# Adding the attention mask to the bias by accumulating transfers, with a new order of work and a written-out last element

### What is the reference?

```python
# stage 0: x (32,256,256): norm over the whole element, silu, matmul, norm, silu, matmul, residual
out = silu(scale * layer_norm(x) + shift) @ W_in + b_in
x   = silu(scale * layer_norm(out) + shift) @ W_out + b_out + x
# stage 1: attention with 16 heads of 16, then a feed-forward of 1024
x = ln(x) * (1 + scale) + shift
q, k, v = x @ Wq + bq, x @ Wk + bk, x @ Wv + bv
scores = einsum('bhqd,bhkd->bhqk', q / sqrt(16), k) + attention_bias
scores = where(src_mask, -inf, scores)
probs  = softmax(scores, axis=-1)
x = x + (ctx @ Wo + bo);  x = x + gelu2((ln(x) * g2 + beta2) @ W1 + b1) @ W2 + b2
# stage 2: one of 8 experts per element, 256 -> 1024 -> 256
h = gelu(x @ Wi[e] + bi[e]);  x = ln(h @ Wo[e] + bo[e] + x) * gamma[e] + beta[e]
# stage 3: finite differences with coefficient grids A (2) and B (3)
f_new = max(f + dt * (-grad(A f) + 0.5 * grad2(B f)), 0)
```

### What does the change do?

The sixteen GpSimd steps per element become four transfers that GpSimd starts, one for four heads, each with an accumulating write: the mask, now `mask * -1e38`, is read four times and added to the bias in place. GpSimd waits for each transfer at a later place of its own order. The queries are no longer negated and the logits step scales by -1 instead. `ident`, weights and the matmuls of a full iteration are the same. The orders of all five queues are new: among others the inverses of the first eight heads are spread earlier and turned right behind the transposes, the mask's load comes later, bank use changes, and ScalarE's work for head 7 moves into the next iteration. The last element's expert and stencil are functions of their own: the GpSimd products are made by VectorE, without the split of the terms into two parts, and four banks take the hidden parts.

```diff
         def logits(dve, h, r):
             return dve.tensor_tensor_reduce(out=probs[:, h % RING, r, :], in0=ST[h % HEADS_PER_GROUP][:, r, :],
-                                            in1=bias[...], scale=1.0, scalar=3.0e38,
+                                            in1=bias[...], scale=-1.0, scalar=3.0e38,
                                             op0=ALU.add, op1=ALU.min, accum_out=neg_max[:, h % 2, r, h:h + 1])
-        def mask_bias(pool, h):
-            t = bias[:, h // HEADS_PER_GROUP % BIAS_BUFFERS, h % HEADS_PER_GROUP, :, :]
-            return pool.tensor_tensor(out=t, in0=mask_far[:, :, :], in1=t, op=ALU.subtract)
+        def mask_bias(pool, g):
+            return pool.dma_start(bias[:, g % BIAS_BUFFERS, :, :, :], mask_far[:, :, :].rearrange("p (h c) n -> p h c n", h=1).to_broadcast([P, HEADS_PER_GROUP, CH, SEQ]),
+                                  accum_op=ALU.add)
+        def mask_settled(pool, added):
+            pool.inc_swdge_sem([added], [16], mode="sub")
+            return pool.drain()
```

GpSimd's new order in an iteration (conditions on the stage left out; `...` is the unchanged body of a step):

```diff
+ rsqrt (third root)
+ wait mask_added3; mask_settled; bias_masked
+ mask_far = mask_u8 * -1e38; wait bias_loaded0; mask_bias(pool, 0)
  x3_bias; rsqrt (first root); rsqrt (fifth root)
+ wait mask_added0; mask_settled; bias_masked
  f = y * gamma; f + beta; product K_MIXED; product K_SECOND; rsqrt (fourth root)
+ wait bias_loaded1; mask_bias(pool, 1)
  diff 0; product K_ROW; product K_RIGHT
+ wait mask_added1; mask_settled; bias_masked
  diff 0 - row
+ wait bias_loaded2; mask_bias(pool, 2)
  rsqrt (second root); product K_LEFT; x_bias; diff 1; x2_bias
+ wait mask_added2; mask_settled; bias_masked
  product K_MIDDLE
+ wait bias_loaded3; mask_bias(pool, 3)
  diff 1 - middle
- sixteen mask_bias(pool, h) between these steps
```

TensorE, around the end of one iteration and the start of the next:

```diff
             if attention is not None:
-                pe.wait_ge(act2_ready, 1)
-                row_major(pe, G[1], gate, w_out).then_inc(mm2_done, 1)
...
                 pe.wait_ge(exp_done, 12)
                 transposes(pe, ST[3], probs[:, 3, :, :]).then_inc(probsT_done, 1)
+                inverse_rows(pe, 0).then_inc(inv_rows_done, 1)
+                hidden_part(pe, G[0], w_ex1, x3T, 1).then_inc(ex1_done, 1)
                 pe.wait_ge(ex_hidden_ready, 1)
+                hidden_part(pe, G[1], w_ex1, x3T, 2).then_inc(ex1_done, 1)
...
+            if front is not None:
+                pe.wait_ge(act2_ready, 1)
+                row_major(pe, G[0], gate, w_out).then_inc(mm2_done, 1)
```

The last element on VectorE, cut to its core:

```diff
+        def vector_end(dve, b):
+            for r in range(CH):
+                dve.wait_ge(ex2_done, r + 1)
+                dve.tensor_tensor(out=y[:, r, :], in0=ST[1 + r][:, r, :], in1=x3_bias[:, r, :], op=ALU.add)
+                dve.bn_stats(out=statB6[:, 2, r, :], in_=y[:, r, :])
...
+            for r in range(CH):
+                dve.scalar_tensor_tensor(out=f[:, r, :], in0=y[:, r, :], scalar=rstdB[:, 2, r:r + 1], in1=ex_rows[:, 2, :], op0=ALU.mult, op1=ALU.add)
+            dve.drain()
+            product(dve, 2, K_SECOND).then_inc(end_second, 1)
+            product(dve, 0, K_MIXED)
+            product(dve, 1, K_ROW)
+            edge_products(dve)
...
+            for dst, k in ((gate, K_RIGHT), (half_w, K_LEFT), (h1, K_MIDDLE)):
+                dve.tensor_tensor(out=dst[:, :, :], in0=coef[:, k, :, :], in1=f[:, :, :], op=ALU.mult)
...
-            for i in range(BATCHES, BATCHES + STAGES - 1):
+            for i in range(BATCHES, BATCHES + STAGES - 2):
                 body(eng, *stages(i))
-    nc = _bacc.Bacc("TRN2", ..., dynamic_dma_scratch_size=1024)
+    nc = _bacc.Bacc("TRN2", ..., dynamic_dma_scratch_size=4096)
```

More of the change, by code:

```diff
@@ L474, in sync_body @@
                 sp.dma_start(w_ex2[:, :, :], d["L2_cond_Wo"][one, :, :].rearrange("a (c p) n -> p (a c) n", p=P)).then_inc(ex2_loaded, 16)
+            if front is not None:
+                sp.dma_start(x[:, :, :], chunked("x", front)).then_inc(x_loaded, 16)
+            if attention is not None:
+                sp.wait_ge(bias_free1, 1)
+                sp.dma_start(bias[:, 1, :, :, :], side("fside", attention, 3)).then_inc(bias_loaded3, 16)
+                settle(sp, bias_free1, 1)
             if last is not None:
@@ L481, in tensor_body @@
         def tensor_body(pe, front, attention, tail, last):
-            if attention is not None:
-                pe.wait_ge(act2_ready, 1)
-                row_major(pe, G[1], gate, w_out).then_inc(mm2_done, 1)
-                settle(pe, act2_ready, 1)
+            if last is not None:
+                pe.wait_ge(ex1_loaded, 16)
+                pe.wait_ge(x3T_ready, 1)
+                hidden_part(pe, G[1], w_ex1, x3T, 0).then_inc(ex1_done, 1)
+                settle(pe, x3T_ready, 1)
+                settle(pe, ex1_loaded, 16)
             if tail is not None:
@@ L522, in tensor_body @@
             if last is not None:
[L523 to L535, removed]
+                pe.wait_ge(ex_hidden_ready, 4)
             if attention is not None:
                 pe.wait_ge(xn_ready, 1)
-                transposes(pe, G[2], x0).then_inc(x1T_done, 1)
+                transposes(pe, G[0], x0).then_inc(x1T_done, 1)
                 settle(pe, xn_ready, 1)
             if last is not None:
-                pe.wait_ge(ex_hidden_ready, 3)
+                pe.wait_ge(ex_hidden_ready, 4)
                 output_part(pe, G[1], w_ex2, 0, 1)
-                settle(pe, ex_hidden_ready, 3)
+                settle(pe, ex_hidden_ready, 4)
                 output_part(pe, G[1], w_ex2, 1, 0)
+            if attention is not None:
+                pe.wait_ge(x1T_ready, 1)
+                feature_major(pe, G[0], w_k, x1T).then_inc(k_done, 1)
+                settle(pe, x1T_ready, 1)
+            if last is not None:
                 output_part(pe, G[1], w_ex2, 1, 1).then_inc(ex2_done, 1)
@@ L567, in tensor_body @@
                 settle(pe, exp_done, 16)
+            if front is not None:
+                pe.wait_ge(stats1_read, 1)
+            if attention is not None:
+                feature_major(pe, G[2], w_q, x1T).then_inc(q_done, 1)
+            if front is not None:
+                settle(pe, stats1_read, 1)
+            if tail is not None:
+                pe.wait_ge(attnT_ready, 1)
                 values(pe, 2)
@@ L706, in scalar_body @@
                 act.activation(probsT[:, 1, :, :], ST[1][:, :, :], ACT.Copy)
+            if last is not None:
+                act.wait_ge(ex1_done, 2)
+                gelu(act, G[0], ACT.Gelu, ex_cols, 1).then_inc(ex_hidden_ready, 1)
+            if tail is not None:
                 act.wait_ge(probsT_done, 11)
@@ L714, in scalar_body @@
                 act.wait_ge(ex1_done, 4)
-                gelu(act, G[2], ACT.Gelu, ex_cols, 3).then_inc(ex_hidden_ready, 1)
+                gelu(act, G[0], ACT.Gelu, ex_cols, 3).then_inc(ex_hidden_ready, 1)
                 settle(act, ex1_done, 4)
+            if tail is not None:
+                act.wait_ge(inv_rows_done, 1)
+                act.activation(inv_rows[:, :], C[:, 1, :], ACT.Copy).then_inc(inv_rows_ready, 1)
+            if attention is not None:
+                act.wait_ge(x1T_done, 1)
+                act.drain()
+                affine(act, x1T, G[0], cond[:, 4:4 + CH], cond[:, 6:6 + CH]).then_inc(x1T_ready_for_dve, 1)
+                act.drain().then_inc(x1T_ready, 1)
+                settle(act, x1T_done, 1)
             if tail is not None:
@@ L782, in scalar_body @@
                 exponential(act, 2, 1).then_inc(exp_done, 1)
+            if last is not None:
+                act.wait_ge(prod_second, 1)
+                act.activation(second_parts[:, 0, :, :], prod[:, 2, :, :], ACT.Copy)
+                settle(act, prod_second, 1)
+            if attention is not None:
                 act.wait_ge(logits_ready, 7)
@@ L787, in scalar_body @@
                 act.drain().then_inc(exp_done, 1)
+            if front is not None:
+                act.wait_ge(mm1_done, 1)
+                affine(act, h1, G[0], None, cols[:, C_BIN:C_BIN + CH]).then_inc(h1_ready, 1)
+                settle(act, mm1_done, 1)
             if tail is not None:
                 act.wait_ge(hT_done, 1)
-                affine(act, hT, G[0], cols[:, C_G2:C_G2 + CH], cols[:, C_BETA2:C_BETA2 + CH]).then_inc(hT_ready, 1)
+                affine(act, hT, G[2], cols[:, C_G2:C_G2 + CH], cols[:, C_BETA2:C_BETA2 + CH]).then_inc(hT_ready, 1)
                 settle(act, hT_done, 1)
@@ L811, in scalar_body @@
                 act.activation(probsT[:, 1, :, :], ST[1][:, :, :], ACT.Copy)
+            if tail is not None:
+                act.wait_ge(ff1_done, 2)
+                gelu(act, G[1], ACT.Gelu_apprx_sigmoid, cols[:, C_FF1:C_FF1 + FC], 1).then_inc(hidden_ready, 1)
+            if attention is not None:
                 act.wait_ge(probsT_done, 3)
@@ L895, in vector_body @@
                 settle(dve, x1T_ready_for_dve, 1)
-            if tail is not None:
-                dve.wait_ge(bias_masked, 15)
```

(154 more changed lines are left out.)

485 lines of the change are left out of this document (198 added, 287 removed).

### Where does the old version spend its time?

The page is one execution under the profiler, slowest core; times in us unless marked ns, Lnnn a source line. Parts: engine busy times, 40 slices in busy tenths (PEclk is TensorE's granted clock), DMA queues, the critical chain, the costliest instruction groups (busy, mean ns, idle before and its releaser), DMA issues.

```text
span 2034.9 us, 42752 instructions
## 1 busy us (share of the span) xinstructions
PE 1929.8 (95%) x13120; PEld 1582.6 (78%) x13120; DVE 1420.9 (70%) x4523; ACT 1415.7 (70%) x3717; POOL 1461.3 (72%) x1194
## 2 busy tenths in 40 slices
PE   4899999999999999999999999999999999999985
PEld 3577888887888888888888778888788788888764
DVE  4777767776766876777777776777676787676542
ACT  1677676777777677777677767677767767777751
POOL 1658777777877778877777877777887777887763
PEclk9899999999999999999999999999999999999998
DMA  6333324343333343333333332433333334333230
GB/s 212 135 124 126 135 88 147 120 138 133 116 108 126 120 148 128 120 118 107 135 133 128 124 135 87 148 120 132 139 116 101 133 120 148 123 121 116 103 117 11
DMA packets 113031, 251.28 MB, mean 123 GB/s; under 512 B 19426, under 2 KB 83170, under 8 KB 96610
## 3 DMA queue, kind: packets, MB, share of 16 engines
q1 hardware_dynamic: 112850, 250.82, 35.9%
q10 hardware_dynamic: 144, 0.02, 0.0%
HBM read 242.42 MB, written 8.39 MB: 123 GB/s over the span
## 4 chain that ended last, share of the span: by engine, by line
POOL 40%; issue 30%; POOLq 26%; DVE 2%; PE 1%; DVEq 1%; ACT 0%
POOL bias L402 23%; POOL x_bias L408 4%; POOLq L1160 3%; POOL rstdB L397 3%; POOLq L1183 3%; POOL x L408 3%; POOL y L1132 3%; POOLq L1185 2%; POOLq L1187 2%; POOLq L1142 2%; POOLq L1144 2%; POOLq L1136 2%; POOL prod L405 2%; POOLq L1169 2%; POOLq L1140 2%
## 5 line engine op out<-in xcount | busy, mean ns | idle before, releaser
L402 POOL TENSOR_TENSOR bias<-mask_far,bias 128x512 f32<-128x512 f32 x512 | 693.6, 1373 | 26.5 <-POOLq L180 20.7
L297 ACT ACTIVATE probs<-probs,neg_max 128x256 f32<-128x256 f32 x1024 | 509.3, 499 | 230.3 <-DVE neg_max L360 227.9
L360 DVE CUSTOM_DVE_ANT_0 probs<-ST,bias 128x256 f32<-128x256 f32 x1024 | 382.7, 419 | 154.7 <-PE ST L244 148.1
L208 PE MATMUL ST<-ident,probs 128*128 128x128 f32 x2048 | 278.2, 274 | 2.1 <-ACT probs L297 2.1
L405 POOL TENSOR_TENSOR prod<-coef,y 128x512 f32<-128x512 f32 x192 | 252.5, 1315 | 28.6 <-issue 10.4
L208 PEld LDWEIGHTS ST<-ident,probs 128*128 128x128 f32 x2048 | 243.7, 142 | 33.0 <-ACT probs L297 4.4
L236 PE MATMUL G<-w_ff,hidden 128*128 128x256 f32 x1024 | 241.3, 385 | 0.0
L230 PE MATMUL G<-hT,w_ex 128*128 128x256 f32 x1024 | 236.6, 379 | 0.8 <-ACT hT L679 0.8
L230 PE MATMUL G<-hT,w_ff 128*128 128x256 f32 x1024 | 231.8, 385 | 5.5 <-ACT hT L290 1.1
L236 PE MATMUL G<-w_ex,hidden 128*128 128x256 f32 x1024 | 234.6, 382 | 0.0
L230 PEld LDWEIGHTS G<-hT,w_ff 128*128 128x128 f32 x1024 | 193.5, 191 | 38.8 <-ACT hT L290 13.3
(11 more groups left out here) (180 smaller groups left out, 3573.6 us busy)
## 6 DMA issues: line engine op xcount, KB each, us to landing
bias<-in_fside SPq DMA_DIRECT2D x128, 1024.0 KB, 4.8
w_ex<-in_L_cond_Wi SPq DMA_DIRECT2D x32, 1024.0 KB, 7.4
w_ex<-in_L_cond_Wo SPq DMA_DIRECT2D x32, 1024.0 KB, 9.1
ex_rows<-in_ex_rows SPq DMA_DIRECT2D x32, 384.0 KB, 4.4
xT<-in_xT SPq DMA_DIRECT2D x32, 256.0 KB, 2.8
x<-in_x SPq DMA_DIRECT2D x32, 256.0 KB, 2.7
out<-res SPq DMA_DIRECT2D x32, 256.0 KB, 2.2
mask_u<-in_mask SPq DMA_DIRECT2D x32, 64.0 KB, 1.8
```

Of the source, the lines that this page charges most:

```text
L208: last = pe.transpose(dst[:, c, r * P:(r + 1) * P], src[:, r, c * P:(c + 1) * P], ident[:, :])
L297: return act.activation(p, p, ACT.Exp, scale=-1.0, bias=neg_max[:, h % 2, r, h:h + 1], accum_out=denom[:, r, column(h):column(h) + 1])
L360: return dve.tensor_tensor_reduce(out=probs[:, h % RING, r, :], in0=ST[h % HEADS_PER_GROUP][:, r, :], in1=bias[:, h // HEADS_PER_GROUP % B ...
L402: return pool.tensor_tensor(out=t, in0=mask_far[:, :, :], in1=t, op=ALU.subtract)
```

### What were the times without the change?

| | before |
|---|---|
| measured, median of 3 (lowest to highest) | 2038.17 us (2037.02 to 2039.58) |
| the profiled execution, its span | 2036.75 us, 2034.9 us |
| TensorE busy (share) | 1929.8 us (95%) |
| VectorE / ScalarE busy | 1420.9 us (70%) / 1415.7 us (70%) |
| GpSimd busy | 1461.3 us (72%) |
| DMA, hardware queue | 250.82 MB, 35.9% of 16 engines |
| 1000 to 1064 us: TensorE, VectorE, ScalarE, GpSimd busy, clock | 62.86, 47.38, 46.41, 47.23 us of 64, 1.00 |
| 2010 to 2035 us: the same | 3.78, 6.57, 1.26, 16.03 us of 25, 0.65 |

### What did the forecast say?

The prediction took TensorE, not GpSimd, to bound the kernel where the change acts. From 2038 us it took 14 for the iterations and 9 for the last element and added 3 for the start: 2018 us, range 1990 to 2065.

### Faster or slower?

The kernel now needs 24.6% more time.

The changed kernel took 2539.97 us (median of 4, 2535.12 to 2544.39) against 2037.73 us before (median of 4): ratio 1.246, 95% interval 1.244 to 1.248. It is 502 us slower, where 2018 us (1990 to 2065) had been forecast. The profiled execution has a span of 2537.2 us.

A forecast was written before the change was run, and what follows sets the result against it.

The forecast's parts named there:

- nearly fits: One bias buffer: 28 us between scores, less some 10 use, 4.8 loading and 10 adding, leaves 3 us.
- at most 1 us per iteration: Removing GpSimd's mask steps can give about 1 us at most, since TensorE waits only 1.0 us of a 60 us iteration.
- The size of the transfer: Accumulating mask transfer of 1 MB, reading both operands and writing one: estimated 9 to 10 us.
- The strongest way to the other side: Accumulating transfer takes 12 us or more beside 6 MB of loads; logits, roots or products 1 to 2 us late; about 2070 us.
- The gain on the path: Earlier second-residual root and moved inverses: half of about 1 us expected, 0.5 us x 29 = 14 us saved.
- the two named waits: TensorE's waits over 25 elements: 13.4 us on the normalised second residual, 12.0 us on the widened inverses.
- The last element: Written out with GpSimd products moved to VectorE: chain of 23 us becomes about 14 us, 9 us saved.
- The start: Start of the kernel, where nothing hides the transfers' longer latency: may lose 3 us.

### Why was the prediction wrong?

It forecast 2018 us (1990 to 2065); 2540 us was measured, and the sign was wrong. Its sum, 14 us gained in the iterations, 9 at the end and 3 lost at the start, had no term for what the four transfers cost in each iteration: it held that landing nearly fits between two uses of a buffer. That is the step that failed. Against a kernel with the same order and no mask at all (1984.9 us) the transfers cost 555 us, most of it through drains.

**The main cause, which the prediction did not have.** The GpSimd order keeps its drains, and three of the four mask transfers per iteration have a drain right behind them. Here such a drain held until the transfer had landed: behind transfers that landed after 12.8, 8.9 and 8.1 us GpSimd stood idle until 0.1 to 0.2 us after each landing, 26 us of an iteration of 77. With only these drains replaced by waits on a semaphore that GpSimd's own steps raise (one drain moved ahead of its transfer), the kernel took 2163.4 us, 377 of the 502 us less. With no transfer under way the same drains cost next to nothing: with the mask left out no such pause of GpSimd was longer than 0.6 us. With the transfers cut to a quarter of the bytes and the drains kept, the pauses shrank with the landing and the kernel took 2037.2 us. That this equals the time before the change is chance: three heads of four had no mask in it.

**How this reached TensorE.** The prediction said that GpSimd is not what binds, so freeing it could bring at most 1 us per iteration. Its busy time did not bind. Its order did: behind the drains stood the release of the masked bias, the sum that makes the third residual, and a term that VectorE waits for ahead of the next logits. TensorE paused 2, 4 and 3 us in an iteration of the trace, and each time came back at a granted clock near 0.5, the lower level of 1.2 GHz, for about 3 to 7 us. From 300 to 1900 us it was busy 1361.95 us in iterations of 77.0 us, 65.5 us each; before, it was 1569.90 us in iterations of 60.3 us, 59.2 us each. So of the 16.7 us that an iteration grew, 10.4 are idle time and 6.3 the same matmuls at a lower mean clock (0.91 against 1.00). The Trainium skill, "TensorE: Matmul & The Clock Gate", Part 1, says that the clock has two levels only, 1.2 and 2.4 GHz. The stretches at 0.50 and 1.00 agree; those with a change inside read between.

**The size of the transfer** was close: estimated 9 to 10 us to landing, measured 8.8 us in the median. What failed was the step from it to "this nearly fits". The prediction took one buffer by itself and set loading, adding and use against 28 us between two of its scores (the scores of the other buffer followed by 26.4 us, at 1022.14 and 1048.51 us of the kernel before, so even this room was smaller). The four transfers share one engine order in which each is settled before the next starts, and they are longer beside other loads: 12.8 us for the one that runs with the expert's weights. With the drains out of the way and GpSimd's stencil steps kept clear of VectorE's normalising steps the kernel still took 2154.9 us, 170 us above the one without a mask.

**The strongest way to the other side**, transfers of 12 us or more and logits and products 1 to 2 us late behind GpSimd's waits, with 2070 us, named the right place, but too small. One of the four transfers took that long; even with the drains out of the way TensorE paused 4 us per iteration, and the time was 2155 to 2163 us. It did not have the drains.

**The gain on the path** was forecast as 0.5 us per iteration. With a mask that costs nothing the iteration is 58.9 us against 60.3, 1.4 us less: the bound of 1 us, taken from the two named waits, was too low. Of the 1.4 us, 0.5 are idle time of TensorE (1.1 to 0.6 us per iteration) and 0.9 its busy time (59.2 to 58.3 us). Of the 0.9, 0.8 stand in the rows of the transposes of the probabilities: 228.4 us for 1696 of them before, 213.6 us for 1741 without a mask, at the same mean of 0.27 us each. The new order groups them otherwise; that this is the reason is not shown.

**The last element** was forecast to save 9 us. From VectorE's last part of the expert's sum to the end of the span it is 15.6 us (2521.6 to 2537.2) against 26.0 us (2008.9 to 2034.9), 10.4 us saved. **The start**, forecast to lose 3 us to the longer latency, lost 11: the first sum of the expert came at 163.0 us in place of 151.7. With steps in place of the transfers it came at 161.6 us, and with no mask at 152.6 us, so in the new order the start loses this to the mask steps as well as to the full transfers.

**The new order** was taken as harmless. With the sixteen steps put back into it the kernel took 2130.0 us, 92 us more than before. There VectorE's normalising steps took 1.35 us in place of 0.41 beside the mask steps, and TensorE stood 4.2 us per iteration in place of 1.1. The order gained only where the mask was left out.

### What carries over to other kernels?

When a transfer is moved to an engine that also computes, go through that engine's order from the start of the transfer to the wait for it, and look for drains: here each held the engine until the data had landed, 7 to 12 us, where the four steps that a transfer replaced had taken 5.5 us. Order the engine's own steps there by a semaphore that they raise; putting them ahead of the transfer should do as well, but was not tried. Then look at what the freed steps run beside: here they slowed two steps of VectorE. Budget a transfer that reads its destination beside the loads that run with it (8.1 us alone, 12.8 us beside the expert's weights), and where one engine waits for several of them in turn, look at each wait in its order and at what stands behind it, not only at the room of the buffer.

### What did the runs show of the hardware?

- A GpSimd drain waits for GpSimd's own accumulating transfers, until 0.1 to 0.2 us after they have landed, though the instruction that started them was over after 1.32 us (0.9 us at 256 KB). Loads that another engine had started did not hold it: with the mask left out no such pause was longer than 0.6 us. GpSimd steps that have no drain ahead of them run meanwhile; one that starts beside the transfer's own instruction takes 0.5 us longer (a root 1.07 us in place of 0.58). The Trainium skill, "Perfetto Trace Analysis", "DMA Instruction — SWDGE (GPSIMD)", says that the profile ends such an instruction when its last descriptor is written, and not when the data has moved. An instruction of 1.32 us against a landing after 8.8 us agrees.
- An accumulating transfer inside SBUF moved its bytes at half the speed of the loads: 134.23 MB took 31.4% of 2537.2 us on all 16 engines, 168 GB/s, and the loads 250.82 MB in 28.7%, 344 GB/s. The Trainium skill, "DMA: Bandwidth & Descriptors", "Anatomy of one DMA — SWDGE (gpsimd) path", gives 2.0 us plus the bytes at 436 GB/s, from which 1 MB is 4.4 us, an estimate. Measured are 8.1 us with nothing else under way, so for this accumulating transfer the formula came out 3.7 us short.
- VectorE's normalising step of 128 x 256 floats, 0.41 us, took 1.4 to 2.5 us while GpSimd steps with two inputs of 128 x 508 or 128 x 512 ran, and 1.35 us beside the mask steps of 1.3 us. The Trainium skill, "SBUF — State Buffer", "SBUF: two separate sides", says that GpSimd shares a pair of ports with VectorE, and that an instruction of GpSimd, or one of VectorE that uses both of its port pairs, holds it for the whole instruction. In the kernel without drains the two normalising steps ended at 1018.5 and 1019.9 us, each 0.1 to 0.2 us behind the end of the GpSimd step beside it, which agrees.
